# A fused attention and mixture-of-experts layer: q and k projected with their dimensions on partitions, and work moved off VectorE

## The diff under test

q and k are projected with their dimensions on partitions and tokens along the free axis (unit qk0 is q, qk1 is k). DVE adds the bias and multiplies by the cosine; ACT copies the bank with the halves swapped between partitions, with the bias; POOL multiplies by the sine and adds; ACT makes the first bf16 plane and POOL the other two. DMAs spread the planes from there, so units tp0 to tp2 and the tile planesT are gone, and planes are kept for two batches. The maxima of eight heads (two groups, not four of four heads) are copied twice on ACT and turned by PE in f32; ACT takes the bf16 high part and DVE forms both rows in one operation. V is copied by ACT without its bias; the bias goes through the output projection once, into the output bias. ACT does the first normalisation with a scale and a shift that POOL makes. The router takes its top two from -1 - exp(-logit) in place of the normalised sigmoid. The order of units is changed with it. The functions rope and max_planes are gone; long runs of removed lines are cut to their first.

```diff
 UNITS = [
-    (0, "qk0", 0), (0, "lg", 5), (0, "mt3", 3),
+    (0, "qk0", 0), (0, "lg", 5), (0, "mt1", 3),
     (1, "tr0", 4), (1, "tr1", 4), (1, "pv0", 3),
-    (2, "at", 4), (2, "pv1", 3), (2, "mt0", 2), (2, "ps", 6),
...
+    (2, "at", 4), (2, "pv1", 3), (2, "ps", 6),
+    (3, "op", 4),
+    (4, "qk1", 0), (4, "mt0", 2),
+    (5, "pv2", 3),
+    (6, "vv", 2),
+    (7, "pv3", 3), (7, "xt", 4),
 ]
 NAMES = [u[1] for u in UNITS]
 LAG = {u[1]: u[2] for u in UNITS}
 BANK = {name: n % 2 for n, name in enumerate(NAMES)}
 MAXLAG = 6
 ITERATIONS = B + MAXLAG
-ROUTE_STEPS = 11
+ROUTE_STEPS = 6
...
-                        pe.wait_ge(emptied[other], turn - LAG[other] + 1)
+                        b = turn - LAG[other]
+                        if other[:2] == "qk":
+                            pe.wait_ge(s_swap[int(other[2])], 4 * b + 4)
+                        else:
+                            pe.wait_ge(emptied[other], b + 1)
...
+            def stack_plane(b, u, j, hh, l):
+                sp.wait_ge(s_high[j], b + 1)
+                if l:
+                    sp.wait_ge(s_rope[j], ROPE * b + 3 + l)
                 for n in range(3 - l):
-                    at = STACK_AT[l] + n * DH
-                    sp.dma_start(stacks[at:at + DH, u, 1, hh], planesT[:, 2 + hh, l, :]).then_inc(s_stack[hh], 16)
+                    at = STACK_AT[l] + n * DH if j else STACK_AT[n] + l * DH
+                    sp.dma_start(stacks[at:at + DH, u, j, hh], planes[:, u, 2 * j + hh, l, :]).then_inc(s_stack[u][hh], 16)
...
-                        was_emptied(sp, i, f"tp{l}")
...
+                    for hh in range(2):
+                        if runs(i, 3):
+                            sp.wait_ge(s_score, 8 * (i - 3) + 4 * hh + 4)
+                        for j in range(2):
+                            for l in range(3):
+                                stack_plane(i - 1, 1 - u, j, hh, l)
...
+            def turn(b, j):
+                two = slice(2 * j, 2 * j + 2)
+                sin = c("sin").unsqueeze(1).to_broadcast([P, 2, S])
+                pool.wait_ge(s_swap[j], 4 * b + 4)
+                pool.tensor_tensor(rope_b[:, two], rope_b[:, two], sin, ALU.mult).then_inc(s_rope[j], 1)
+                pool.wait_ge(s_cos[j], 2 * b + 2)
+                pool.wait_ge(s_rope[j], ROPE * b + 1)
+                pool.tensor_tensor(rope_a[:, two], rope_a[:, two], rope_b[:, two], ALU.add).then_inc(s_rope[j], 1)
+            def split(b, u, j):
+                two = slice(2 * j, 2 * j + 2)
+                pool.wait_ge(s_high[j], b + 1)
+                pool.tensor_tensor(rope_b[:, two], rope_a[:, two], planes[:, u, two, 0], ALU.subtract).then_inc(s_rope[j], 1)
+                pool.wait_ge(s_rope[j], ROPE * b + 3)
+                pool.tensor_scalar(planes[:, u, two, 1], rope_b[:, two], 1.0, 0.0, ALU.mult, ALU.add).then_inc(s_rope[j], 1)
+                pool.wait_ge(s_rope[j], ROPE * b + 4)
+                pool.tensor_tensor(planes[:, u, two, 2], rope_b[:, two], planes[:, u, two, 1],
+                                   ALU.subtract).then_inc(s_rope[j], 1)
+            def residual(b, u):
+                pool.wait_ge(s_xn[u], 8 * (b - u) + 16)
+                if b >= 1:
+                    pool.wait_ge(emptied["op"], b)
+                else:
+                    pool.wait_ge(s_bo, 1)
+                pool.tensor_tensor(xb[:], xn[:, u], bo_sb[:].unsqueeze(1).to_broadcast([P, ST, D]),
+                                   ALU.add).then_inc(s_xb, 1)
+            def scale_and_shift(b):
+                pool.wait_ge(s_mom, ST * b + ST)
+                pool.tensor_scalar(vareps[:], moments[:, :, 1], 1.0, EPS, ALU.mult, ALU.add).then_inc(s_ve, 1)
+                if b >= 1:
+                    pool.wait_ge(s_x1, ST * b)
+                pool.tensor_scalar(shift[:], moments[:, :, 0], -1.0, 0.0, ALU.mult, ALU.add).then_inc(s_ve, 1)
+                pool.wait_ge(s_ve, 2 * b + 2)
+                pool.tensor_tensor(rstd[:], vareps[:], half_neg[:, 0:ST], ALU.pow).then_inc(s_rstd, 1)
+                pool.wait_ge(s_rstd, b + 1)
+                pool.tensor_tensor(shift[:], shift[:], rstd[:], ALU.mult).then_inc(s_shift, 1)
...
+                    residual(i - 4, u)
+                if runs(i, 0):
+                    if i == 0:
+                        pool.wait_ge(s_const, 16)
+                    turn(i, 0)
+                if runs(i, 6):
+                    place_rows(i - 6, 0)
+                if runs(i, 0):
+                    split(i, u, 0)
+                if runs(i, 6):
+                    place_rows(i - 6, 1)
+                if runs(i, 0):
+                    turn(i, 1)
                 if runs(i, 4):
-                    pool.wait_ge(s_mom, ST * b + ST)
...
+                    scale_and_shift(i - 4)
+                if runs(i, 0):
+                    split(i, u, 1)
...
+            def high_plane(b, u, j):
+                act.wait_ge(s_rope[j], ROPE * b + 2)
+                if b >= 2:
+                    for half in s_stack[u]:
+                        act.wait_ge(half, 16 * STACK_DMAS * (b // 2))
+                two = slice(2 * j, 2 * j + 2)
+                nc.scalar.copy(planes[:, u, two, 0], rope_a[:, two]).then_inc(s_high[j], 1)
+            def normalise(b):
+                act.wait_ge(s_shift, b + 1)
+                for t in range(ST):
+                    nc.scalar.activation(x1[:, ST * b + t, 0:D], y[:, t, :], ACT.Identity, scale=rstd[:, t:t + 1],
+                                         bias=shift[:, t:t + 1]).then_inc(s_x1, 1)
+            def maxima_twice(b, g):
+                act.wait_ge(s_red, 16 * b + 8 * g + 8)
+                nc.scalar.copy(max_twice[:, :, g].rearrange("p t (l h) -> p t l h", l=2),
+                               negmax[:, :, g].unsqueeze(2).to_broadcast([P, ST, 2, 8])).then_inc(s_twice, 1)
+            def first_expert(b):
+                act.wait_ge(s_route, ROUTE_STEPS * b + 5)
+                nc.scalar.copy(x1[:, ST * b:ST * b + ST, D + 1], best_i[:, :, 0]).then_inc(s_first, 1)
...
+                    if step == 0 and runs(i, 3):
+                        maxima_twice(i - 3, 1)
+                    if step == 4 and runs(i, 2):
+                        maxima_twice(i - 2, 0)
...
-                            empty(i, name, mT[:, g, :], unit(name, BF16)[0:8, 0:S])
+                            is_filled(act, i, name)
+                            nc.scalar.copy(max_hi[:, g, :], unit(name)[0:16, 0:S]).then_inc(s_mhi, 1)
                             was_emptied(act, i, name)
-                            act.dma_start(stacks[QROWS:SROWS, (u + ulag) % 2, 0, g // 2, 4 * (g % 2):4 * (g % 2) + 4, :],
+                            act.dma_start(stacks[QROWS:SROWS, (u + ulag) % 2, 0, g],
                                           mT[:, g, :]).then_inc(s_mrows[g], 16)
-                        elif name[:2] == "tp":
...
+                        elif name == "vv":
+                            if i - ulag >= 2:
+                                act.wait_ge(filled["pv3"], i - ulag - 1)
+                            empty(i, name, V[:, u, :, :, 0:DH], unit(name).rearrange("p (t h d) -> p t h d", t=ST, h=H))
+                        elif name[:2] == "qk":
+                            j = int(name[2])
+                            is_filled(act, i, name)
+                            act.wait_ge(s_cos[j], 2 * i + 2)
+                            if i >= 1:
+                                act.wait_ge(s_rope[j], ROPE * i)
+                            h = P // 2
+                            for part in range(2):
+                                n = 2 * j + part
+                                for lo, other in ((0, h), (h, 0)):
+                                    nc.scalar.activation(rope_b[lo:lo + h, n, :],
+                                                         unit(name)[other:other + h, part * S:part * S + S], ACT.Identity,
+                                                         bias=bqk_sb[other:other + h, n:n + 1]).then_inc(s_swap[j], 1)
...
+                    if step == 2 and runs(i, 0):
+                        high_plane(i, u, 0)
+                    if step == 5 and runs(i, 0):
+                        high_plane(i, u, 1)
+                    if step == 6 and runs(i, 4):
+                        normalise(i - 4)
+                    if step == 4 and runs(i, 5):
+                        first_expert(i - 5)
...
-            def max_planes(b, g):
...
+                if b >= 1 and h % 8 == 0:
+                    dve.wait_ge(s_twice, 2 * (b - 1) + h // 8 + 1)
+                V_.tensor_reduce(negmax[:, :, h // 8, h % 8], ps_max[:, h % 2], X, ALU.max, negate=True).then_inc(s_red, 1)
             def unit_out(i, u, name):
                 b = i - LAG[name]
                 is_filled(dve, i, name)
                 if name[:2] == "qk":
-                    t = int(name[2])
+                    j = int(name[2])
                     if i >= 1:
-                        dve.wait_ge(s_rope, 16 * (b - 1) + 8 * t + 3)
```

(123 more changed lines are left out.)

88 lines of the change are left out of this document (7 added, 81 removed), and 5 rows, old and new, of the table UNITS.

## What the kernel has to compute

```python
q = (x @ q_w.T + q_b).reshape(B, S, H, Dh).transpose(0, 2, 1, 3)   # k, v likewise
q, k = apply_rope(q), apply_rope(k)            # x * cos + rotate_half(x) * sin
attn = jnp.einsum('bhqd,bhkd->bhqk', q, k) * Dh ** -0.5
out = jnp.einsum('bhqk,bhkd->bhqd', jax.nn.softmax(attn, axis=-1), v)
x = layernorm(x + out.transpose(0, 2, 1, 3).reshape(B, S, D) @ out_w.T + out_b)
p = jax.nn.sigmoid(x @ gate_w.T); p = p / p.sum(-1)
w, idx = top_k(p, 2); w = w / w.sum(-1)        # combine[t, e] from w, idx
gate, up = split(einsum('th,ehf->etf', x, gate_up_proj))
y = einsum('eti,eih->eth', silu(gate) * up, down_proj)
x = layernorm(x + einsum('eth,te->th', y, combine))
```

## Baseline

| | |
|---|---|
| time, median of 3 runs | 720.01 us (719.26 to 720.14) |
| the profiled execution's own time | 719.83 us |
| its span | 717.9 us |
| PE busy | 556.7 us (78%) |
| DVE busy | 518.6 us (72%) |
| POOL busy | 407.9 us (57%) |
| ACT busy | 294.0 us (41%) |
| chain that ended last | PE 50%, DVE 32%, issue 6%, DMA 3% |

### Profiler output for the unedited kernel

The page is one execution under the profiler, slowest core; times in us unless marked ns, Lnnn a source line. Parts: engine busy times, 40 slices in busy tenths (PEclk is TensorE's granted clock), DMA queues, the critical chain, the costliest instruction groups (busy, mean ns, idle before and its releaser), DMA issues.

```text
span 717.9 us, 14784 instructions
## 1 busy us (share of the span) xinstructions
PE 556.7 (78%) x4100; PEld 380.7 (53%) x4101; DVE 518.6 (72%) x1425; ACT 294.0 (41%) x524; POOL 407.9 (57%) x473
## 2 busy tenths in 40 slices
PE   4588899999898898898898898725999999990000
PEld 1245565655655655655655665513877778770000
DVE  6287788889889889889889877341455556464998
ACT  0135555555555555545555654310333333340000
POOL 1776776687787787787887523361355455451000
PEclk9579999999999999999999999855999999995555
DMA  8264535352452452452352440416445454447813
GB/s 295 67 213 120 153 100 159 90 151 60 118 149 63 113 151 61 116 146 67 115 139 55 119 129 31 146 60 174 136 141 161 133 144 149 132 125 251 305 67 109
DMA packets 104409, 93.55 MB, mean 130 GB/s; under 512 B 11632, under 2 KB 94832, under 8 KB 104048
## 3 DMA queue, kind: packets, MB, share of 16 engines
q1 hardware_dynamic: 96544, 72.55, 35.2%
q0 software_dynamic: 6912, 18.95, 7.7%
q10 hardware_dynamic: 896, 1.32, 0.7%
HBM read 44.21 MB, written 27.36 MB: 100 GB/s over the span
## 4 chain that ended last, share of the span: by engine, by line
PE 50%; DVE 32%; issue 6%; DMA 3%; SPq 3%; ACT 2%; POOL 1%; ACTq 1%; POOLq 0%; DVEq 0%
PE ps_score L967 11%; DVE negmax L563 7%; PE ps_unit L875 6%; PE ps_unit L985 5%; PE ps_score L821 5%; PE ps_max L833 5%; PE ps_unit L846 5%; PE ps_unit L897 4%; DVE planes L770 3%; DVE mplanes L568 3%; PE ps_score L959 3%; PE ps_unit L890 2%; DVE mplanes L570 2%; DVE attn L589 2%; DVE z_stats L776 1%
## 5 line engine op out<-in xcount | busy, mean ns | idle before, releaser
L563 DVE TENSOR_REDUCE negmax<-ps_max 128x2 f32<-128x512 f32 x256 | 171.4, 684 | 30.8 <-PE ps_max L833 29.6
L464 ACT ACTIVATE probs<-ps_score 128x1024 f32<-128x1024 f32 x128 | 130.9, 1025 | 45.4 <-PE ps_score L821 39.5
L443 POOL DMA_INDIRECT ys_dram<-planes,answer_i x80 | 76.5, 956 | 85.9 <-DVE planes L737 71.9
L833 PE MATMUL ps_max<-stacks 96*128 96x256 bf16 x512 | 100.6, 280 | 7.9 <-DMA stacks<-planesT 5.2
L967 PE MATMUL ps_score<-wgu,V 128*128 x320 | 87.8, 398 | 0.0
L821 PE MATMUL ps_score<-stacks 98*128 98x256 bf16 x512 | 77.4, 273 | 0.0
L411 POOL DMA_INDIRECT xs_dram<-x,slot_i x64 | 63.2, 987 | 18.8 <-issue 17.1
L875 PE MATMUL ps_unit<-probs,V 128*32 128x256 f32 x1024 | 68.5, 385 | 5.5 <-DVE attn L589 4.7
L846 PE MATMUL ps_unit<-wqk,xT_qk 128*128 128x512 f32 x128 | 67.8, 658 | 5.9 <-DMA bqk_sb<-in_bqk 5.8
L720 DVE COPY V<-ps_max 128x128 f32<-128x128 f32 x80 | 23.4, 292 | 63.4 <-PE ps_max L979 63.2
L455 ACT COPY planesT<-ps_unit 128x1024 bf16<-128x1024 bf16 x48 | 48.4, 1009 | 45.7 <-PE ps_unit L860 33.6
(11 more groups left out here) (130 smaller groups left out, 1070.5 us busy)
## 6 DMA issues: line engine op xcount, KB each, us to landing
stacks<-planesT SPq DMA_DIRECT2D x384, 64.0 KB
probs<-xs_dram SPq DMA_DIRECT2D x80, 129.0 KB, 2.1
xT_qk<-in_xT SPq DMA_DIRECT2D x16, 256.0 KB, 3.5
wgu<-in_gup SPq DMA_DIRECT2D x4, 1024.0 KB, 8.1
xT_v<-in_xT SPq DMA_DIRECT2D x16, 256.0 KB, 3.8
xn<-in_x SPq DMA_DIRECT2D x16, 256.0 KB, 4.1
wgu<-ys_dram SPq DMA_DIRECT2D x4, 1024.0 KB, 12.1
stacks<-ys_dram SPq DMA_DIRECT2D x4, 1024.0 KB, 13.4
```

Source lines behind the costliest of these rows:

```text
L443: pool.indirect_dma_start(out=ys_dram, out_offset=bass.IndirectOffsetOnAxis(ap=answer_i[:, u4:u4 + 1], axis=0), in_=yb[:, u4, :], in_offse ...
L464: nc.scalar.activation(probs[:, slot], ps_score[:, pair % 2], ACT.Exp, scale=SCALE).then_inc(s_exp, 1)
L563: V_.tensor_reduce(negmax[:, :, h], ps_max[:, h % 2], X, ALU.max, negate=True).then_inc(s_red, 1)
L833: mm = T.matmul(ps_max[:, head % 2, qt, :], stacks[0:QROWS, par, 0, head // 8, head % 8, qt * P:(qt + 1) * P], stacks[0:QROWS, par, 1, hea ...
```

## Measured

Run time went up by 8.4%.

The changed kernel takes 780.83 us (778.68 to 781.15) against 720.08 us (719.26 to 720.58): ratio 1.084, 95% interval 1.082 to 1.086. It is slower by 61 us, where 688 us was forecast, with a range of 668 to 712 us. An execution over 1.5% above the fastest of its kernel is left out of medians and ratios.

A forecast was written before the change was run, and what follows sets the result against it. PE was taken to become the limit: 22.9 us of work a batch plus new waits, 25 us expected against 27.03 us. Sixteen batches at 2.0 us save 32 us, giving 688 us, between 668 and 712 us.

The forecast's parts named there:

- VectorE (DVE) would be relieved: Attention stage: DVE loses 4.0 us of maxima planes and 1.5 us of scaling a batch, among others, falling to some 17 us.
- 18 us forecast for each: Attention stage, per batch: ACT about 18 us in all after losses and gains; POOL falls from about 22 to 18 us.
- PE the limit: Attention stage: PE loses 1.8 us of plane transposes a batch, leaving 22.9 us, and becomes what bounds the batch.
- about 1 us: PE's wait per batch for the q, k bank, free only after two DVE products and four ACT copies near 0.37 us.
- perhaps another 1 us: PE's wait for the first eight heads' max rows, turned one step before the scores, with ACT copy, DVE sum, DMA between.
- way to the other side: Both PE waits total over 4 us a batch behind ACT's ordered work: 27.6 us a batch, 729 us; slower had chance 0.13.

## Looking back

### Why the prediction was wrong

The main cause: projecting q and k with their dimensions on partitions put eight copies between partition halves, 3.9 us a batch, into ScalarE's fixed queue, and TensorE (PE) waits behind them, for the PSUM bank that they read and for the work queued after them. With these copies left out, and all else of the change in place, the kernel took 713.9 us in place of 780.8 us, under the 720.1 us of before. That kernel leaves out a part of the layer, so its time shows the cause and is no time that a repaired kernel is known to reach.

- That VectorE (DVE) would be relieved was right: 17.2 us a batch were measured, 17 us were forecast, against 23.7 us before. ScalarE (ACT) and GpSimd came out at 17.9 and 17.8 us, with 18 us forecast for each. And the relief is worth something, with PE's shorter work: in the batches behind the last q, k projection a turn takes 21.8 us in place of 22.7 us, and with the copies left out the whole kernel has a ratio of 0.986.
- The forecast made PE the limit, with 22.9 us of work a batch and about 2 us of waits on top. The work is near that (24.5 us busy, of which some 5.4 us ran at half clock; about 22 us without that), but PE idled 6.2 us a batch.
- The step that failed is the size of the new waits, put at about 2 us a batch in all: "about 1 us" for the bank of q and k and "perhaps another 1 us" for the max rows, the rows of negated maxima that the scores need. Measured were 2.4 + 2.0 = 4.4 us for the bank and 1.35 us for the rows. The bank is free after 0.86 us of DVE and 1.95 us of ACT one behind the other, twice a batch, and a copy takes 0.47 us and not 0.37 us: the row that was taken for it was a copy of 128 partitions straight across, without a bias, and these have a bias and cross from one half to the other; no run separates the two. On the turn of k, DVE and ACT work from 412.4 to 415.3 us, and PE had 0.5 us left to do. What stood between the two users of the bank on PE should have been added up; it was about 1 us for q and 1 us for k.
- The clock had no term at all. The rows of before showed 1.00 throughout, and that was carried over. It held there with no PE wait of over 1.5 us; here it fell to 0.50, the 1.2 GHz level, once a batch, behind the longest wait (2.4 us), and the V projection ran in 3.36 us in place of 1.89 us. With idle matmuls put into the waits, which makes nothing that PE waits for come sooner, the kernel took 753.2 us with the clock at 1.00: 27.6 us of the 61 us come back with the clock alone.
- The forecast's way to the other side named the right two waits, with 27.6 us a batch. It was 30.7 us: 1.6 us more of busy PE than the 22.9 us assumed, and 1.5 us more idle than the 4.7 us. Without the half clock PE would have been busy about 22 us (an estimate: half of the 5.4 us taken off).
- Undoing one wait did little, and this could not be read from the waits' sum. With the bank emptied at once by DVE, about 4 us of its waits a batch went, and the kernel took 775.9 us: the wait for the max rows, which queue behind the same copies on ScalarE, grew from 1.35 to over 3 us. With the maxima turned before k is projected, 3.8 us of waits a batch went, and the kernel took 773.5 us: a wait of 1.7 us for other work behind the copies came in their place, and one of 1.8 us because the maxima were now turned before DVE had made the last of them. With the order of q's step changed as well it took 779.0 us. The clock still fell in all three. Moving 1.4 us a batch of other work off ScalarE (the scaling and the expert note, back to DVE) gave 782.1 us, nothing, and left PE's waits as they were. With each four copies replaced by one of 0.6 us, at the same place in the queue, the kernel took 740.3 us.

DVE and ACT read the bank one after the other because the kernel makes ACT wait for DVE's products; whether it has to is not shown by a run. The Trainium skill has a reason for such a wait in PSUM — Partial Sum Buffer, section "PSUM bank collisions raise a hardware error": two engines must not touch one bank in the same partitions at once, reads included. No run here shows it, and letting them read side by side was not tried.

What stays open: why the last batches come to the same length in kernels with different waits (30.71 us five times in a row in the changed kernel, 30.73 us four times with the maxima turned first, 30.6 to 30.9 us with the scaling on DVE). With the clock held at 1.00 it was 28.7 us, so the fall of the clock may have to do with it, but no run isolates how. Open too is how much of the loss is the bank and how much the queue: both act through the same copies, and taking the bank's hold away alone gave 5 us.

### What to carry to other kernels

When work is moved to an engine with room, ask not how much it is busy but what stands behind the new work in its queue: add up the chain from the producer's last matmul to the release of the buffer, and set it against the work that PE has until it needs that buffer. Where such waits come in every turn, look at the granted clock behind them as well: here holding it at full speed gave back 27.6 us of the 61 us lost. To see whether a cause is a single wait, leave the suspected work out whole (here 67 us less); taking its waits away one by one (5 and 7 us less) mostly moved them.

### What the runs showed that was not expected

- More work made the kernel faster: twelve idle matmuls a batch in the waits took the time from 780.8 to 753.2 us, the granted clock over 200 to 430 us from 0.88 to 1.00.
- A copy from 64 partitions of PSUM to the other 64, with a bias, took 469 ns for 256 columns; a straight copy of 128 partitions and as many columns 368 ns in the same kernel. The four copies from SBUF, crossing as well but without the bias, took 1.69 us together, 0.42 us each.
- The small DMA of the max rows (8 KB) took 2.3 us from issue to its waiting matmul (2.9 us with one copy, 2.6 us with none, one batch read in each), more than the three operations that make the rows take together (0.4, 0.36 and 0.47 us).
